# Two second-layer steps of seven expert units in rounded products, and three reorderings, in a fused attention and mixture-of-experts kernel

### What does this kernel compute?

```python
x = x + xattn0(layernorm(x), ctx)          # attention weights, softmax
x = x + moe(layernorm(x))                  # below
x = x + xattn1(ctx, ctx, mask, pad, layernorm(x))   # softmax of masked scores * x
x = x + lut_ffn(x)                         # w = lut[idx]; silu(x@gate) * (x@up) @ down

def moe(x):                                # 1024 tokens, 8 experts, 2 per token, 160 slots per expert and rank
    for k in range(2):
        buf = tokens of expert e, in slots
        h = gelu(buf @ w1 + b1); y = h @ w2 + b2       # 256 -> 1024 -> 256
        y = y + gelu(buf @ wd) @ wu                    # rank 32
        out = out + y[slot of the token] * weight
    sh = gelu(x @ sw1 + sb1) @ sw2 + sb2 + gelu(x @ swd) @ swu
    return out + 0.2 * sh
```

### Which lines change?

1. In units 2 to 8 (those that are neither shared nor the first behind the shared one) the second layer of steps 3 and 5 runs on rounded operands. ACT copies the step's weights and hidden rows (the two full chunks, 256 columns) into `h_hi`, DVE subtracts to get `h_lo`, and PE's `second_rounded` multiplies high by high, low by high and high by low. The third chunk keeps the full-precision form.
2. At the end of unit 0, PE's `third_slots(0)` and `expert_rows(1, 1)` each move ahead of the work that stood before them, DVE's `third_rows_done` moves ahead of `weight_rows`, and `weights_done` behind `rows_lo(3, 1, SLOTS)`.
3. ACT's exponentials of batch 1 move from between two Gelus of unit 9 to behind the last of them.
4. In the last stage DVE's `finish(0)` moves from tile 10 to 11, the sums of batch 3 from tile 13 to 11 and 12 (a row each), and its normalisation from 14 to 13.

```diff
+ROUNDED = (3, 5)
...
+            def second_rounded(u, s, loads):
+
+                i = ROUNDED.index(s)
+                pe.wait_ge(pair_lo_ok, u * 4 + 2 * i - 6)
+                for c in range(2):
+                    rows = slice(c * P, (c + 1) * P)
+                    for j, (h, w) in enumerate(((h_hi, h_hi), (h_lo, h_hi), (h_hi, h_lo))):
+                        mm = pe.matmul(yb[0][:, c * D:(c + 1) * D], h[:, 2 + i, rows], w[:, i, :],
+                                       start=False, stop=False, skip_group_check=True)
+                mm.then_inc(mm2, 1)
...
+                        elif s == 8:
+                            third_slots(0)
...
+                    elif s - LAG in ROUNDED and not shared and not after_shared:
+                        second_rounded(u, s - LAG, loads)
...
-                        elif s == 8:
-                            third_slots(0)
...
+            expert_rows(1, 1)
             slot_weights()
-            expert_rows(1, 1)
             second(0, STEPS - 1, True, 0)
...
+            def pair_weights_hi(u, turn, i):
+
+                s = ROUNDED[i]
+                act.wait_ge(raw2_in[turn][s // 3], (u - turn) * 8 + 16)
+                act.wait_ge(mm2, u * STEPS - STEPS + s + 1)
+                copy(h_hi[:, i, :], raw2[:, turn, s, :]).then_inc(pair_hi_ok, 1)
+
+            def pair_rows_hi(u, turn, i):
+
+                s = ROUNDED[i]
+                act.wait_ge(h32_ok, u * NF + s)
+                copy(h_hi[:, 2 + i, :], hidden(s - 1, False, turn)[:, 0:S]).then_inc(pair_hi_ok, 1)
...
                     gelu(u, g, s, shared, turn)
+                    if not shared and not after_shared and s in ROUNDED:
+                        pair_rows_hi(u, turn, ROUNDED.index(s))
...
                         split_hi(g + AHEAD, (s + AHEAD) % STEPS, u + (s + AHEAD) // STEPS)
+                    if not shared and not after_shared and s + 1 in ROUNDED:
+                        pair_weights_hi(u, turn, ROUNDED.index(s + 1))
...
                     if u_is(u, E + 1) and s == 6:
                         exps(1, 0)
-                        exps(1, 1)
...
+            exps(1, 1)
             x3T_copy(0)
...
+            def pair_lo(u, turn, i):
+
+                s = ROUNDED[i]
+                dve.wait_ge(pair_hi_ok, u * 4 + 2 * i - 7)
+                dve.wait_ge(mm2, u * STEPS - STEPS + s + 1)
+                dve.tensor_tensor(h_lo[:, i, :], raw2[:, turn, s, :], h_hi[:, i, :].bitcast(F32), ALU.subtract)\
+                    .then_inc(pair_lo_ok, 1)
+                dve.wait_ge(pair_hi_ok, u * 4 + 2 * i - 6)
+                dve.tensor_tensor(h_lo[:, 2 + i, :], hidden(s - 1, False, turn)[:, 0:S], h_hi[:, 2 + i, :].bitcast(F32),
+                                  ALU.subtract).then_inc(pair_lo_ok, 1)
...
                 for s in range(STEPS):
+                    if not shared and not after_shared and s in ROUNDED:
+                        pair_lo(u, turn, ROUNDED.index(s))
...
                 elif s == 3:
                     rows_done()
+                elif s == 4:
+                    third_rows_done()
                     weight_rows()
-                elif s == 5:
-                    third_rows_done()
-                elif s == 8:
-                    weights_done()
...
             rows_lo(3, 1, SLOTS)
+            weights_done()
...
-                if f == 4 and b > 0:
+                if n == NG + 5 or f == 4 and b > 1:
                     finish(b - 1)
...
+                elif n == 11:
+                    add_probs(1, 3, 4, (0,))
+                elif n == 12:
+                    add_probs(1, 3, 4, (1,))
                 elif n == 13:
-                    add_probs(1, 3, 4)
-                elif n == 14:
                     norm_x(4, 3, x3n_ok)
```

More of the change, by code:

```diff
@@ L303, in program @@
         low_third_ok = sem("low_third_ok")
+        pair_hi_ok = sem("pair_hi_ok")
+        pair_lo_ok = sem("pair_lo_ok")
         up_hi_ok = sem("up_hi_ok")
```

### What does the profiler show before the change?

How to read it: one execution, slowest core, us unless ns; L and a number is a source line. 1 busy time by engine, 2 the same in 40 slices (tenths; PEclk the granted TensorE clock), 3 DMA queues, 4 the chain that set the end, 5 groups by cost and what they waited for, 6 DMA issues and landing times.

```text
span 302.7 us, 5910 instructions
## 1 busy us (share of the span) xinstructions
PE 290.1 (96%) x1931; PEld 251.9 (83%) x1931; DVE 243.2 (80%) x647; ACT 155.2 (51%) x369; POOL 116.3 (38%) x144
## 2 busy tenths in 40 slices
PE   8988999969999999999999999999999899999895
PEld 6545688859898998989899888999888699999795
DVE  4888878848998988889888899898974778796733
ACT  2677985415554655646556555655533634535210
POOL 7527410351328074380834706051051215442431
PEclk9999999999999999999999999999999999999999
DMA  7933206550949448293573926446034000010102
GB/s 214 333 137 88 90 0 191 176 173 2 299 166 260 175 83 305 61 298 128 133 253 69 326 93 168 171 79 226 1 43 141 0 3 0 0 36 1 36 1 70
DMA packets 21858, 38.07 MB, mean 126 GB/s; under 512 B 3147, under 2 KB 12427, under 8 KB 21836
## 3 DMA queue, kind: packets, MB, share of 16 engines
q1 hardware_dynamic: 17356, 32.55, 32.6%
q0 software_dynamic: 4480, 5.25, 9.2%
HBM read 31.37 MB, written 6.42 MB: 125 GB/s over the span
## 4 chain that ended last, share of the span: by engine, by line
PE 69%; DVE 11%; ACT 7%; DMA 5%; POOL 4%; issue 3%; SPq 0%; DVEq 0%; POOLq 0%; ACTq 0%
PE hb L811 25%; PE yb L830 24%; PE yb L845 5%; PE hb L959 4%; PE tb L711 4%; DVE bst L1231 1%; POOL rstd L472 1%; DMA xg<-xnorm_dram,row_of 1%; DMA x<-xacc_dram 1%; DVE xn L1237 1%; PE rb L976 1%; DMA xacc_dram<-ysb,third_row 1%; PE yb L959 1%; ACT sm L1024 1%; DMA projw<-projw_dram 1%
## 5 line engine op out<-in xcount | busy, mean ns | idle before, releaser
L830 PE MATMUL yb<-raw,h 128*128 128x256 f32 x384 | 96.5, 379 | 1.4 <-ACT h L1137 1.4
L830 PEld LDWEIGHTS yb<-raw,h 128*128 128x128 f32 x384 | 69.1, 189 | 8.8 <-ACT h L1137 1.8
L1137 ACT ACTIVATE h<-hb,b 128x320 f32<-128x320 f32 (+1 forms) x80 | 44.6, 558 | 58.4 <-PE hb L811 57.1
L811 PE MATMUL hb<-xT_hi,w_hi 128*128 128x320 f32 (+1 forms) x180 | 71.2, 396 | 0.5 <-ACT small L1141 0.5
L811 PE MATMUL hb<-xT_lo,w_hi 128*128 128x320 f32 (+1 forms) x180 | 58.7, 326 | 0.0
L811 PE MATMUL hb<-xT_hi,w_lo 128*128 128x320 f32 (+1 forms) x180 | 58.6, 326 | 0.0
L573 POOL DMA_INDIRECT xacc_dram<-ysb,row_of x16 | 28.2, 1764 | 78.5 <-ACT ysb L1004 76.0
L1263 DVE COPY_PREDICATED pick<-bits,pick 128x544 int32<-128x544 uint8 x56 | 43.3, 773 | 0.6
L557 POOL DMA_INDIRECT xg<-xnorm_dram,row_of x24 | 28.7, 1196 | 32.5 <-DVE row_of L1535 16.3
L1648 DVE TENSOR_TENSOR w_lo<-raw,w_hi 128x256 fp32r<-128x256 f32 x84 | 34.5, 415 | 6.6 <-ACT w_hi L1004 6.5
L811 PEld LDWEIGHTS hb<-xT_hi,w_hi 128*128 128x128 f32 x180 | 33.9, 189 | 5.1 <-issue 2.2
(11 more groups left out here) (241 smaller groups left out, 513.5 us busy)
## 6 DMA issues: line engine op xcount, KB each, us to landing
raw<-w1pack_dram SPq DMA_DIRECT2D x30, 384.0 KB, 3.7
raw<-w2pack_dram SPq DMA_DIRECT2D x30, 384.0 KB, 5.4
idx<-idx_dram SPq DMA_DIRECT2D x8, 272.0 KB, 6.6
x<-x_dram SPq DMA_DIRECT2D x4, 256.0 KB, 4.3
xnorm_dram<-xn SPq DMA_DIRECT2D x2, 512.0 KB, 5.5
xacc_dram<-x SPq DMA_DIRECT2D x2, 512.0 KB, 8.3
x<-xacc_dram SPq DMA_DIRECT2D x4, 256.0 KB, 4.4
out_dram<-x SPq DMA_DIRECT2D x3, 256.0 KB, 2.1
```

Of the source, the lines that this page charges most:

```text
L811: mm = pe.matmul(hb[s % RING][:, 0:n], w[:, s, k * P:(k + 1) * P], a[:, turn, k, 0:n], start=(i == 0), stop=(i == len(terms) - 1))
L830: mm = pe.matmul(yb[c // 2][:, (c % 2) * D:(c % 2 + 1) * D], h, w, start=(s == 0 and c % 2 == 0), stop=(s == STEPS - 1), skip_group_check= ...
L1137: act.activation(hidden(s - 1, shared, turn), bank[:, 0:n], ACT.Gelu, bias=b1[:, expert, s - 1:s])\
```

### How fast was the old version?

| what | value |
|---|---|
| timed runs | 301.19 us median of 3 (301.11 to 302.14) |
| the profiled execution | 304.5 us |
| its span in the trace | 302.7 us |
| busy share of the span: PE, PE's weight loads, DVE, ACT, POOL | 96%, 83%, 80%, 51%, 38% |
| granted TensorE clock | 1.00 |

### What was predicted before the run?

PE, busy 96% of the 302.7 us span, was taken as the bound. Terms -2.2 - 1.0 - 0.95 - 0.85 = -5.0 took the median from 301.19 to 296.2 us; own range 295.2 to 296.9, wide range 294.9 to 298.9.

### Faster or slower?

New time over old: 0.987, so faster.

The changed kernel takes 298.05 us as the median of 20 runs, the kernel before beside it 302.28 us (20 runs). The ratio is 0.987, 95% interval 0.985 to 0.9889: 1.3% faster, 3.9 us. The time is 1.85 us above the predicted 296.2. It lies inside the wide range, 294.9 to 298.9, but outside the range of the prediction's own case, 295.2 to 296.9, to which it gave 0.40.

The account below looks back on a forecast made before the run.

Parts of the forecast that it names:

- the prediction's own case: Whole kernel: all four terms come as priced, -5.0 us, median 296.2, range 295.2 to 296.9; chance 0.40.
- A: Units 2 to 8: two rounded second-layer steps each save PE 0.155 us a step, -2.2 us over 14 steps.
- B: End of unit 0: third gather lands sooner without the refill beside it, transposes 1.4 us sooner, slot_weights +0.4; -1.0 us.
- C: Unit 9: batch 1's exponentials behind the last Gelu end PE's 1.39 us Gelu wait, part returns waiting for xn; -0.95 us.
- D: Last stage: PE's 1.09 us wait for batch 3's xn goes, some 0.3 returns at the next down step; -0.85 us.
- R2: Rival, units 2 to 8: PE waits for the rounded pairs, the steps gain 0, total -2.8, 298.4 us; chance 0.13.
- R3: Rival, units 2 to 8: added subtractions make DVE the bound, slower, 307.6 us at 0.9 us each; chance 0.04.
- R1: Rival, end of unit 0: third gather lands no sooner, +0.4 there, total -3.6, 297.6 us; chance 0.25.
- The long sum: Last stage, DVE: a sum running long when POOL subtracts beside it may add 0.5 us to batch 3's second row.

Follow-up runs that it names:

- no_start: Kernel after with the old order at the end of unit 0 put back; ratio to the kernel before 0.986, median span 295.35 us.
- no_exps: Kernel after with batch 1's exponentials back in front of the last Gelu; ratio to the kernel before 0.985, median span 296.35 us.
- only_exps: Kernel before with only batch 1's exponentials moved behind the last Gelu; ratio 0.9919, median span 299.7 us.
- only_sums: Kernel before with only the last stage's changes (finish of batch 0, sums and normalisation of batch 3); ratio 0.9947, median span 298.85 us.
- twelve_more: Kernel before with 12 more matmuls in TensorE's warm-up, same number of columns; ratio 0.997 (0.9935 to 1.0005), median span down 1.25 us.
- before_again: Kernel before, unchanged, traced a second time; median 302.64 us, ratio 1.0013, profiled span 300.8 us.
- only_start: Kernel before with only the end-of-unit-0 order changed; ratio 0.9996, median span 301.0 us.
- late_refill: Kernel before with SyncE's first refill for unit 2 waiting for three more low halves of the weights, so issued behind the third gather; ratio 0.9993.
- only_rounded: Kernel before with only the two rounded second-layer steps in units 2 to 8; ratio 0.9867, median span 297.05 us.
- dve_plus_four: Kernel after with VectorE's weight subtraction done three times in each rounded step, four more per unit; 307.69 us, ratio to the kernel before 1.0196.

### Why was the prediction right in sum, and where not?

| term | predicted | shown | by |
|---|---|---|---|
| A, the rounded steps | -2.2 | -2.1 | 7 units of 18.26 instead of 18.56 |
| B, the start | -1.0 | +0.75 | no_start: 295.35 against 296.1 |
| C, the exponentials | -0.95 | -0.25, alone -0.9 | no_exps, only_exps |
| D, batch 3 | -0.85 | -1.3 | 39.85 to 38.53 in the chain; only_sums -1.65 |
| the fetch that moved | not seen | -1.25 | twelve_more |

From a kernel before with median spans of 300.25 to 300.6, the shown terms lead to 296.1 to 296.5, and the kernel after has 296.1. The traces separate the middle terms without the scatter of medians. From unit 1's first layer to the first `gate_up`:

| traces | x | us |
|---|---|---|
| before_again, only_start | late | 177.83 |
| only_exps (C) | late | 176.92 |
| late_refill, twelve_more | in time | 176.18, 176.08 |
| only_rounded, no_exps (A) | in time | 174.06, 174.02 |
| after, no_start (A and C) | in time | 173.75 |

A is -2.0 to -2.1, the late share of `x` 1.7 where it comes, C -0.9 beside a late `x` and -0.3 without. The first two traces agree: 1.4 us of their 6.4 is unit 1's start (68.11 against 66.74), 3.8 this stretch, 1.3 D.

**A was right**, in the duration of a step (0.72 for 0.71), in the unit (18.26 for 18.25), and in that the pairs come in time. DVE's busy time was put at 17.6; it is 17.5 to 18.0. Rival R2, PE waiting for the pairs, did not happen, and R3's mechanism needs some subtractions more than the change has; with four more dve_plus_four has it.

**B is the step that failed.** The prediction saw the mechanism right: the gather's slowness came with the refill beside it (the table of landings shows it, and R1 falls, since the third gather is quick in all other traces), and the new order lands it in 2.46 us. Against its own trace B even came out at -1.4. It failed in this sentence: "Without that company I give it 2.9: landed at 63.3, transposes at 63.4, 1.4 sooner", which takes the 64.78 of one trace as what the kernel before does. It does so in two of its eight traces with the old order (before, only_sums); in the others (the four of the table, twelve_more, no_start) the transposes begin at 62.3 to 62.6 without a wait, and against those the new order puts unit 1's first layer at 66.7 to 67.2 (66.3 in dve_plus_four, where POOL was early) and not at 65.7 to 65.9. The +0.4 that the prediction gave to `slot_weights` behind the transposes was the term that stayed, at 0.5; the rest of the cost is PE's wait for a gather that the old order hides behind `slot_weights`.

**C's mechanism was right and its size holds alone** (-0.9 for -0.95); beside the rounded steps most of it is gone, since `x` returns in time. The prediction added A and C as if they were apart. They were not, through a fetch that neither edit names. C's 1.39 us was the wake of the late `x`: where `x` is in time (late_refill, twelve_more), PE does not wait for the Gelu even in the old order.

**D's mechanism was right in each part** (the wait gone, 1.83 us on DVE for 1/std where 1.9 was put, 0.31 at the down step where 0.3 was put). Mis-sized was the price of that last stop, which the prediction took off the 1.09 us as new. The kernel before has stops of its own there: 0.28 us more than the usual distance ahead of the down step at 284.49, and 0.2 ahead of the one at 278.15 (0.33 us apart), which the change has not. The long sum that might have added 0.5 us did not come either: the sums took 0.49 and 0.48. D came out a little past its better bound, -1.25.

**The base.** The sum was made against the profiled execution (304.5 us) and moved down by 3.3 to a median of three runs, 301.19. With 20 runs the median is 302.28. From there the prediction would have been 297.3, and what is left, 0.75 us, is the errors in B (1.75 too good), C (0.7 too good), D (0.45 too bad) and the fetch that was not seen (1.25). That they nearly cancel was luck: the fetch stands in no term of the prediction, and it pays for most of what B lost.

What stays open: why POOL begins the first gather 0.5 to 0.6 us after the start of the DVE instruction that writes the row numbers in some traces and 0.8 to 1.1 us after in others, which is the larger part of what loses the race in the old order (in before and only_sums the refill is also 0.2 us sooner). That the late share of `x` sat on the engine of the fetch was not read either; only its time and number agree. I did not try placing the fetch on purpose inside the window in a kernel with rounded steps.

### What carries over to other kernels?

A wait on a transfer that one trace shows is one draw: take a second trace of the kernel before, and price the edit against both, before a large term is built on it. When an edit makes a faraway and untouched transfer quicker or slower, look in the DMA view for a packet of kind "instruction" in its window, and move it with a few instructions elsewhere before crediting the edit. And an order that ends a race also takes away the cover that made the race harmless: ask what stood in front of the wait.

### What was not expected of the hardware?

- One instruction fetch of 0.02 MB (queue q8, 11 in a run) took 1.0 to 1.25 us of one DMA engine beside the load of `x`. In all six traces where it came 1.2 to 2.6 us behind the issue of these 256 KB transfers, one of the 16 shares of a transfer landed 1.3 to 1.8 us behind the others, and in four of them an engine waited for it. Lengthening TensorE's program by 12 matmuls moved the fetch from 2.4 us behind the load's issue to 4.2 us before it.
- An indirect gather of 64 rows took 2.4 to 2.6 us with a 384 KB load issued 1.3 us or more after it, and 4.1 to 4.3 us with the load issued 0.5 us after it.
- The part of an execution outside the span is 1.7 to 1.8 us in most, but up to 2.9 in single ones (298.6 around a span of 295.7 for the kernel after).
